# Experts' first steps woven later beside the next batch's projection and norm

## The chip, the core and the metric

The kernel runs on one core of a Trainium2 chip. The metric is the device time of one execution in microseconds; the lower the better. The median of three runs before the change is 4088.61 us.

## The reference

Eight residual layers over a tensor of 4 x 1024 x 256, each followed by a layernorm: `x = layernorm(x + layer(x))`. Two of them matter here. Both work on one batch element of 1024 tokens at a time.

The last layer is a mixture of experts:

```python
shared = _silu_and_mul(x @ shared_gate_up_w.T) @ shared_down_w.T
shared = shared * sigmoid(x @ shared_gate_w.T)
probs = softmax(x @ gate_w.T)
routing_weights, selected_experts = top_k(probs, 2)
for e in range(8):
    w_e = where(selected_experts == e, routing_weights, 0).sum(-1)
    h = _silu_and_mul(x @ w13[e].T) @ w2[e].T
    combined = combined + w_e[:, None] * h
out = shared + combined
```

The first layer is an attention of 16 heads of 16 columns, with 4 key heads, rms-normed and rotated queries and keys, causal, its scores capped before the softmax:

```python
q = rope(rmsnorm(x @ Wq.T)); k = rope(rmsnorm(x @ Wk.T)); v = x @ Wv.T
att = 50 * tanh((q @ k.T / sqrt(D)) / 50)
y = softmax(att) @ v
```

## The kernel before

**Batches and stages.** `build` (L1947) prepares weights and runs the front of the attention for batch 0, then loops over three batches, and calls `batch` (L2248) once more for the fourth. A pass takes one batch element through the other layers one after the other. In the three looped passes the last stage is woven: `Experts` (L2461) of this batch beside `Front` (L1342) of the next. The fourth pass has the experts alone.

**The order.** Every engine gets one instruction stream, written as Python generators that yield a stamp before each piece of work. `weave` (L190) runs the pieces of both programs in order of their stamps, on each engine by itself. A stamp only decides the order of the instructions; each engine works strictly in that order and waits on semaphores. `stamps` (L196) is a piecewise linear map. `Experts` numbers its steps, `self.order`, and stamps step i with `pace(i / len(self.order))`; for `Front` the pace is the identity.

**The experts' steps** are 119. First the router's matmuls and the turning of the logits ("route", "turn"); then, for each of 12 steps (six packages of weights, two halves of 512 tokens), two or three units. A unit n has a gate side "g" and an up side "u" on TensorE, six matmuls each of 128 rows and 512 columns (L2643; high and low parts of both factors make three products, twice for the two halves of the contraction). ScalarE takes the tanh of the gate side (L2705), VectorE multiplies (`opening`, L2776, and one step later `gate`, L2795) and casts the high part (L133, called in `high`), GpSimd subtracts it to give the low part (L2728). Unit 5 is a small one, whose gate and up share one side, so that its "u" is empty on TensorE. After each step but the first come the four down products "d" of the step before (L2664), into the same two banks of PSUM; VectorE adds them to X (L2813). VectorE makes the router's shares (`route_shares`, L2745) with unit 1 and picks the two experts (`route_pick`, L2753) with units 2 and 3. Ahead of g5 the gates are turned (L2610) and ScalarE copies them (L2696); SyncE stores them and loads them back as shares. SyncE loads each next package of weights (`load_up`, L2448) when the last unit that reads the buffer is done.

The list begins: route, turn, g0, u0, g1, u1, g2, u2, g3, u3, g4, u4, gates, g5, u5, d0 (four times), g6, u6, g7, u7, g8, u8, d1 (four times).

**The front's stamps.** `Project` (L895): eight tiles, stamped 0, 1.5, ... 10.5 (ScalarE casts L937, GpSimd makes the low part L949, TensorE L916, ScalarE moves the result out L927 to L929). `NormRope` (L953): sums of squares (L999), rotation (L976, L981, L985) of chunks of 3, 3 and 2 tiles from stamps 6, 11.5 and 17 on; the third chunk's rotation is GpSimd's; root (L1025) at 17.6; plus epsilon (L1012) and reciprocal (L1013); normalisation (L989) at 18.8 and 19.4 on VectorE and 22.4 on GpSimd; sums of values (L1056) at 28. `CappedAttention` (L1061): casts of the first heads at 22.2, turning (L1242) of keys at 27.6 and queries at 30.3, then 16 heads of five segments each, segment g stamped 33 + 2.7 g: scores (L1260, L1264), tanh (L1332), exponential (L1339), weighing of values (L1284), with the division (L1146) of the head before.

Of the kernel before, what the change touches and what calls it, by code (L numbers as in the profile page):

```python
# [145 lines left out]
def raw_and_low(nc, c, name, shape):  # L146

    with sbuf(nc, name + "_raw", shape, F32) as raw:
        pass
    return raw, c.enter_context(sbuf(nc, name, shape, FR))  # L150
# [45 lines left out]
def stamps(*points):  # L196

    xs, ys = zip(*points)
    return lambda x: float(np.interp(x, xs, ys))
# [2048 lines left out]
def batch(nc, whole, b, more, x_loaded, dram, out, W, WH, X, XT, Y0, ident, negq, negk, ones, BIAS, diag, NA, e50,  # L2248
# [46 lines left out]
    with Core(nc) as core:  # L2295

        with ExitStack() as c:
            ring = Ring(nc, c, core, scratch)
            if more:
                raw, low = raw_and_low(nc, c, "next_xt", [P, KC, T])  # L2300
                xt_sent = core.sem("next_xt_sent")
                source = dram["xt"][:, :, T:(B + 1) * T]
                xt_loads = [(raw[:, :, :], source[:, :, bass.ds(b * T, T)], xt_sent)]
            else:
                xt_loads = []
            with ExitStack() as c2:
                def sb(name, shape, dt=F32):
                    return c2.enter_context(sbuf(nc, name, shape, dt))
                QK, V = sb("a3qk", [P, NT, 288]), sb("a3v", [P, NT, 32])
                Y, YT = sb("a3y", [P, NT, C]), sb("a3yt", [P, KC, T])  # L2310
                with ExitStack() as c4:
                    SQ = c4.enter_context(sbuf(nc, "a3sq", [P, NT, 288], F32))
                    project_tokens(nc, core, "p3", XT, both("w3"),
                                   [(0, 288, lambda t, a, e: QK[:, t, a:e]),
                                    (288, 320, lambda t, a, e: V[:, t, 0:32])], SQ, xt_loads, fill=ring)
                    norm_rope(nc, core, "r3", QK, SQ, 9, 32, *ROPE[1], True, 3)
                attention(nc, core, "a3", QK, V, Y, (ident, identf, negq), D=32, NH=8, q0=0, k0=256,
                          kv_of=lambda i, u: 0, kper=False, cap=False, scale=1.0 / 16.0,
                          SV=None, U=4)
                close_layer(nc, core, "c6", X, XT, identf, eps, dense(YT, W["w3o"]), light=True,  # L2320
                            turning=(Y, YT, 2))
            given = rows(out, b * NT, NT)
            if more:
                source = dram["x"][:, NT:B * NT, :]
                next_x = (source[:, bass.ds(b * NT, NT), :], x_loaded)
                moe = Experts(nc, c, core, "h3", ring, X, XT, identf, both("wr"), W["idx"][:, :], eps,
                              scratch["gates"], given, next_x, stamps((0.0, 0.0), (0.22, 38.0), (1.0, 228.0),
                                                                       (1.2, 300.0)), True)
                ahead = Front(nc, c, core, "next", raw, low, (xt_sent, 16), both("w0qkv"), Y0,
                              (ident, identf, negk), e50, ROPE[0], lambda s: s)  # L2330
                with nc.Block() as block:
                    @block.sync
                    def _(sp):
                        weave(moe.sync(sp))

                    @block.tensor
                    def _(pe):
                        weave(moe.tensor(pe), ahead.tensor(pe))

                    @block.vector  # L2340
                    def _(dve):
                        weave(moe.vector(dve), ahead.vector(dve))

                    @block.scalar
                    def _(act):
                        weave(moe.scalar(act), ahead.scalar(act))

                    @block.gpsimd
                    def _(pool):
                        weave(moe.gpsimd(pool), ahead.gpsimd(pool))  # L2350
            else:
                moe = Experts(nc, c, core, "h3", ring, X, XT, identf, both("wr"), W["idx"][:, :], eps,
                              scratch["gates"], given, None, lambda s: s, False)
                with nc.Block() as block:  # L2354
                    @block.sync
                    def _(sp):
                        weave(moe.sync(sp))

                    @block.tensor
                    def _(pe):  # L2360
                        weave(moe.tensor(pe))

                    @block.vector
                    def _(dve):
                        weave(moe.vector(dve))

                    @block.scalar
                    def _(act):
                        weave(moe.scalar(act))

                    @block.gpsimd
                    def _(pool):
                        weave(moe.gpsimd(pool))
# [578 lines left out]
```

## Time and profile before

| | |
|---|---|
| median of three runs | 4088.61 us (4086.57 to 4095.01) |
| the profiled execution | 4090.05 us |
| its span | 4088.3 us |
| TensorE busy | 3628.5 us (89%), 32526 matmuls |
| VectorE busy | 2350.7 us (57%) |
| ScalarE busy | 1946.6 us (48%) |
| GpSimd busy | 983.4 us (24%) |
| granted TensorE clock, mean | 0.969 |
| woven stages, router's first matmul | 889.7, 1902.3 and 2912.2 us |

The span runs from the first to the last instruction of the execution. A busy time is the time in which an engine has an instruction under way; matmuls overlap, so that their single durations add up to more. The granted clock is a share of TensorE's full 2.4 GHz. Times in the trace are microseconds from the span's start. A row of the windows view has a stretch of the span and its length, then the busy microseconds (and, in brackets, the instructions) of TensorE's matmuls, its weight loads, VectorE, ScalarE and GpSimd, then the mean granted clock, the DMA engines' busy share and the GB/s moved. In a timeline "x4" says that four such instructions are merged, and square brackets hold the engine's idle time ahead of the row and what ended it.

### The profile page before, as it was taken

What the parts mean: (1) busy time and instruction counts of PE and PEld (TensorE: products, weight loads), DVE (VectorE), ACT (ScalarE), POOL (GpSimd) and SP (SyncE); (2) the same over time, 40 slices, a digit from 0 to 9 for tenths busy, and PEclk for the clock granted to TensorE, in tenths of its full rate; (3) what the DMA queues carried; (4) which work ended last, traced back from release to release, by engine and by line L of the source; (5) the groups of instructions that cost most, each with busy time, mean ns of one, the idle gap of its engine ahead of it and who ended that gap; (6) DMA issues with size and microseconds to landing.
All of it is one profiled execution on the core that took longest, in us unless ns stands there. A gap on an engine that the chain in (4) does not pass through costs nothing. (4 is left out here: it accounts for less than half of the span.)

```text
span 4088.3 us, 84716 instructions
## 1 busy us (share of the span) xinstructions
PE 3628.5 (89%) x32526; PEld 2735.4 (67%) x32526; DVE 2350.7 (57%) x5487; ACT 1946.6 (48%) x3116; POOL 983.4 (24%) x1701
## 2 busy tenths in 40 slices
PE   5789998998979998898897999889899799888998
PEld 3468666776657766676665786567676577656776
DVE  6554586655436458665543645856544355585656
ACT  5952356344664336534566432653456642364421
POOL 4502132313210213221321021422232001242212
PEclk7999999998989999999998999999999899999999
DMA  5620000101212000100221200010021120001012
GB/s 186 238 83 32 6 2 4 52 1 55 82 40 85 24 1 2 53 3 1 71 68 48 93 6 1 2 55 1 1 94 50 42 93 6 1 2 45 2 58 95
DMA packets 59505, 182.55 MB, mean 45 GB/s; under 512 B 8534, under 2 KB 10328, under 8 KB 54520
## 3 DMA queue, kind: packets, MB, share of 16 engines
q1 hardware_dynamic: 59128, 177.43, 12.1%
q8 instruction: 248, 4.06, 0.4%
q14 instruction: 129, 1.06, 0.1%
HBM read 148.44 MB, written 28.97 MB: 43 GB/s over the span
## 5 line engine op out<-in xcount | busy, mean ns | idle before, releaser
L788 DVE TENSOR_REDUCE a_MX<-a_S 128x1 f32<-128x512 f32 (+2 forms) x864 | 445.5, 552 | 68.1 <-PE a_S L599 55.6
L732 ACT ACTIVATE a_P<-a_S 128x1024 f32<-128x1024 f32 (+1 forms) x360 | 333.1, 939 | 290.4 <-PE a_S L572 289.9
L1332 ACT ACTIVATE next_a_P<-next_bank 128x1024 f32<-128x1024 f32 (+1 forms) x240 | 225.3, 939 | 238.9 <-PE next_bank L1260 197.9
L595 PE MATMUL a_S<-a_KT,a_QT 96*128 96x512 bf16 (+2 forms) x864 | 284.8, 332 | 42.3 <-DVE a_MX L788 39.7
L572 PE MATMUL a_S<-a_QT,a_KT 99*128 99x128 bf16 (+6 forms) x1680 | 283.2, 276 | 3.8 <-ACT a_P L732 2.6
L2728 POOL TENSOR_TENSOR h_hl<-h_g,h_hh 128x512 fp32r<-128x512 f32 (+1 forms) x102 | 131.1, 1286 | 451.9 <-DVE h_hh L133 451.9
L1339 ACT ACTIVATE next_a_P<-next_a_P 128x1024 f32<-128x1024 f32 (+1 forms) x240 | 231.4, 966 | 0.0
L635 PE MATMUL a_O<-a_P,a_Vh 128*32 128x128 f32 (+1 forms) x5184 | 224.6, 276 | 4.4 <-POOL a_P L336 3.0
L336 POOL TENSOR_SCALAR_AFFINE_SELECT a_P<-a_P 128x128 f32<-128x128 f32 (+2 forms) x360 | 126.3, 363 | 365.2 <-ACT a_P L732 342.8
L1284 PE MATMUL next_bank<-next_a_P,next_a_Vh 128*32 128x128 f32 x3456 | 150.8, 290 | 55.6 <-ACT next_a_P L1339 39.4
L635 PEld LDWEIGHTS a_O<-a_P,a_Vh 128*32 128x32 f32 (+1 forms) x5184 | 182.0, 118 | 24.2 <-issue 11.4
L572 PEld LDWEIGHTS a_S<-a_QT,a_KT 99*128 99x128 bf16 (+1 forms) x1680 | 134.8, 98 | 78.0 <-issue 16.2
L2776 DVE SCALAR_TENSOR_TENSOR h_g<-h_g,h_pg 128x512 f32<-128x512 f32 (+1 forms) x102 | 70.1, 687 | 190.2 <-ACT h_g L2705 189.8
L595 PEld LDWEIGHTS a_S<-a_KT,a_QT 96*128 96x128 bf16 x864 | 83.4, 97 | 140.4 <-DVE a_MX L788 93.2
L100 PE MATMUL a_S<-h_w0qkv 128*128 128x384 f32 x714 | 171.1, 366 | 3.3 <-PEq L210 2.2
L1538 ACT ACTIVATE c_rs<-c_mv,eps 128x1 f32<-128x1 f32 x168 | 49.4, 294 | 245.3 <-DVE c_mv L1502 242.4
L1260 PE MATMUL next_bank<-next_a_QT,next_a_KT 128*128 128x128 bf16 (+2 forms) x864 | 160.1, 282 | 0.0
L1284 PEld LDWEIGHTS next_bank<-next_a_P,next_a_Vh 128*32 128x32 f32 x3456 | 84.0, 112 | 95.2 <-ACT next_a_P L1339 46.8
L1501 DVE BATCH_NORM_STATS2 c_st<-c_ps 128x6 f32<-128x256 f32 x120 | 51.8, 432 | 147.7 <-PE c_ps L1452 147.7
L100 PEld LDWEIGHTS a_S<-h_w0qkv 128*128 128x128 f32 x714 | 120.1, 190 | 10.6 <-issue 4.7
L599 PE MATMUL a_S<-negqb,ident 128*128 128x128 bf16 x576 | 126.9, 220 | 0.0
L1642 POOL TENSOR_TENSOR f1hl<-f_g,f1hh 128x512 fp32r<-128x512 f32 x48 | 62.0, 1291 | 227.7 <-DVE f1hh L133 227.7
(1155 smaller groups left out, 10389.7 us busy)
## 6 DMA issues: line engine op xcount, KB each, us to landing
h_shares<-gates SPq DMA_DIRECT2D x48, 256.0 KB, 4.4
f3uph<-cut_wup_h SPq DMA_DIRECT2D x12, 768.0 KB, 6.3
f3upl<-cut_wup_l SPq DMA_DIRECT2D x12, 768.0 KB, 7.7
f_w0f<-tern_w0f SPq DMA_DIRECT2D x6, 1024.0 KB, 6.2
f3dnh<-cut_wdn_h SPq DMA_DIRECT2D x15, 384.0 KB, 3.3
f3dnl<-cut_wdn_l SPq DMA_DIRECT2D x15, 384.0 KB, 3.9
X<-in_x SPq DMA_DIRECT2D x8, 512.0 KB, 3.6
out_tokens<-X SPq DMA_DIRECT2D x8, 512.0 KB, 2.6
```

Source lines behind the costliest of these rows:

```text
L100: self.nc.tensor.matmul(bank[:, 0:w.shape[2]], w[:, 0, 0:P], w[:, 1, :], start=True, stop=True, skip_group_check=True)
L572: last = nc.tensor.matmul(dst, KT[0:r, u if kper else 0, j, kb * P:(kb + 1) * P], QT[0:r, u, j, qb * P:(qb + w) * P], start=first, stop=en ...
L595: last = nc.tensor.matmul(dst, QT[0:ROWS, u, 0, qb * P:(qb + 1) * P], KT[0:ROWS, u if kper else 0, 0, a * P:e * P], start=True, stop=(e <= ...
L599: last = nc.tensor.matmul(dst[:, (e - a - 1) * P:(e - a) * P], ident[:, :], negq[:, :], start=False, stop=True, skip_group_check=True)
L635: last = nc.tensor.matmul(O[gr * GW:(gr + 1) * GW, sl * P:(sl + 1) * P], v, p, start=(s == 0 and r == 0), stop=True, skip_group_check=True)
L732: nc.scalar.activation(Pb[(u * NS + s) % NPB][:, 0:w], src[:, 0:w], ACT.Exp, scale=50.0 if cap else scale).then_inc(exp_done, 1)
L788: nc.vector.tensor_reduce(MX[:, qb, (a // 4):(a // 4) + 1], S1[(u * NC + ci) % 2][:, 0:(e - a) * P], AX.X, ALU.max).then_inc(mx_taken, 1)
L1260: last = nc.tensor.matmul(dst, self.KT[:, n // 4 % 2, kb * P:(kb + 1) * P], self.QT[:, n % 2, qb * P:(qb + w) * P], start=True, stop=qb != kb,
L1284: last = nc.tensor.matmul(self.O[gr * self.GW:(gr + 1) * self.GW, sl * P:(sl + 1) * P], self.Vh[:, n // 4 % 2, kb, :], self.Pb[g % self.NP ...
L1332: nc.scalar.activation(self.Pb[g % self.NPB][:, 0:w], self.Sp[g % 2][:, 0:w], ACT.Tanh, scale=0.25 / 50.0).then_inc(self.tanh_done, 1)
L1339: nc.scalar.activation(p, p, ACT.Exp, scale=50.0).then_inc(self.exp_done, 1)
L2728: self.nc.gpsimd.tensor_tensor(self.H[1][k % 2][0:r, j, :], self.G[n % self.SLOTS][0:r, :], f32(self.H[0][k % 2][0:r, j, :]), ALU.subtract ...
```

## The change

One point of the experts' pace in the woven stage moves. Of their steps, 10 in 100 are stamped up to 38, where 22 in 100 were; the rest, 90 in 100 in place of 78, lie evenly from 38 to 228. Nothing else is touched: the same instructions are issued, in another order.

```diff
                 moe = Experts(nc, c, core, "h3", ring, X, XT, identf, both("wr"), W["idx"][:, :], eps,
-                              scratch["gates"], given, next_x, stamps((0.0, 0.0), (0.22, 38.0), (1.0, 228.0),
-                                                                       (1.2, 300.0)), True)
+                              scratch["gates"], given, next_x, stamps((0.0, 0.0), (0.1, 38.0), (1.0, 228.0), (1.2, 300.0)), True)
```

## Rows read from the trace of the kernel before

**Rows 1.** Windows view: first woven stage, other fronts; stretch, length, engines' busy us

```profile
889.70:962.70 73.00, 54.57 (x289) 43.30 (x289) 42.92 (x80) 20.96 (x49) 28.46 (x48) 0.81 0.13 44
962.70:1188.30 225.60, 214.11 (x2227) 157.95 (x2226) 111.10 (x240) 141.66 (x168) 58.94 (x82) 1.00 0.16 52
1188.30:1217.70 29.40, 16.11 (x192) 9.59 (x190) 6.81 (x28) 24.53 (x32) 0.00 (x0) 0.69 0.21 72
1902.30:1972.70 70.40, 52.00 (x288) 40.59 (x288) 42.88 (x80) 20.85 (x49) 28.49 (x48) 0.85 0.15 46
2912.20:2981.30 69.10, 52.81 (x289) 40.71 (x290) 43.06 (x80) 20.86 (x49) 28.39 (x48) 0.85 0.14 47
```

**Rows 2.** Waits of TensorE in the first front: total, times, longest, in us

```profile
PE h_pg L2610 <- DVE h_g L2795: 4.4, 1, 4.4
PE h_pg L2664 <- DVE h_g L2776: 4.1, 1, 4.1
```

**Rows 3.** Timeline of TensorE: start, duration, line, output<-inputs, shape

```profile
902.90 0.39 PE L2643 MATMUL h_pu<-XTh,f3uph 128*128 128x512 f32 x1
...
904.30 0.34 PE L916 MATMUL next_bank<-h_w0qkv,next_p_xh 128*128 128x384 f32 x1
...
967.52 0.36 PE L2664 MATMUL h_pg<-f3dnh,h_hh 128*128 128x256 f32 x1 [1.81 <-issue]
...
969.74 0.39 PE L1260 MATMUL next_bank<-next_a_QT,next_a_KT 128*128 128x512 bf16 x1
```

**Rows 4.** Timeline of ScalarE in the first front

```profile
903.75 0.23 ACT L929 ACTIVATE next_v<-next_bank 128x64 f32<-128x64 f32 x1
...
933.89 0.59 ACT L2696 ACTIVATE h_shares<-h_pu 8x512 f32<-8x512 f32 x1 [0.27 <-PE h_pu L2610]
```

**Rows 5.** VectorE's groups in the first front: count, busy us, mean ns

```profile
L2795 DVE TENSOR_TENSOR h_g<-h_g,h_pu 128x512 f32<-128x512 f32 x6 | 4.1, 686 | 2.1 <-PE h_pu L2643 2.0
...
L976 DVE TENSOR_TENSOR next_rot<-next_qk,sinw 128x384 f32<-128x384 f32 (+1 forms) x8 | 3.7, 468 | 0.2
L981 DVE TENSOR_TENSOR next_qk<-next_qk,cosw 128x768 f32<-128x768 f32 (+1 forms) x4 | 3.5, 868 | 0.1
L999 DVE TENSOR_REDUCE next_r_rms<-next_sq 128x60 f32<-128x960 f32 (+1 forms) x3 | 3.1, 1034 | 0.0
...
L985 DVE TENSOR_TENSOR next_qk<-next_qk,next_rot 128x960 f32<-128x960 f32 x2 | 2.3, 1158 | 0.1
```

**Rows 6.** Timeline of VectorE in the first front

```profile
917.82 0.42 DVE L133 CAST h_hh<-h_g 128x512 fp32r<-128x512 f32 x1
...
921.02 1.15 DVE L976 TENSOR_TENSOR next_rot<-next_qk,sinw 128x384 f32<-128x384 f32 x2
...
936.15 1.25 DVE L1012 TENSOR_SCALAR next_r_rms<-next_r_rms 128x160 f32<-128x160 f32 x1 [3.89 <-ACT next_r_rms L1025]
...
938.62 2.92 DVE L989 TENSOR_TENSOR next_qk<-next_qk,next_r_rms 128x960 f32<-128x960 f32 x2
```

**Rows 7.** Timeline of GpSimd in the first front

```profile
933.63 2.31 POOL L976 TENSOR_TENSOR next_rot<-next_qk,sinw 128x256 f32<-128x256 f32 x4
...
937.93 1.53 POOL L985 TENSOR_TENSOR next_qk<-next_qk,next_rot 128x640 f32<-128x640 f32 x1
...
945.16 1.28 POOL L989 TENSOR_TENSOR next_qk<-next_qk,next_r_rms 128x640 f32<-128x640 f32 x1
```

**Rows 8.** Timelines of three engines in the kernel's very first front

```profile
10.80 0.72 ACT L937 ACTIVATE first_p_xh<-first_xt_raw 128x256 fp32r<-128x256 f32 x2 [8.70 <-DMA first_xt_raw<-in_xt]
...
33.67 0.24 DVE L1012 TENSOR_SCALAR first_r_rms<-first_r_rms 128x160 f32<-128x160 f32 x1 [0.40 <-ACT first_r_rms L1025]
...
38.12 1.28 POOL L989 TENSOR_TENSOR first_qk<-first_qk,first_r_rms 128x640 f32<-128x640 f32 x1
```

**Rows 9.** The page's sixth part, DMA issues: size, us to landing

```profile
f3upl<-cut_wup_l SPq DMA_DIRECT2D x12, 768.0 KB, 7.7
```

**Rows 10.** Windows view, projections of the very first front

```profile
14.00:28.00 14.00, 9.75 (x44) 7.51 (x42) 8.80 (x13) 8.83 (x30) 6.02 (x14) 1.00 1.07 360
```

## The prediction

> **What bounds the kernel now.** Three of the four passes over a batch end in a woven stage, in which the experts of this batch and the front of the next batch's attention share every engine. The change touches this stage alone. I first cut the first woven stage with the windows view [rows 1]. From the router's first matmul to the first score matmul of the capped heads, 73.0 us, TensorE is busy 54.6 us, and its granted clock averages 0.81, so parts ran at 1.2 GHz instead of 2.4. I call this the front. In the heads, the 225.6 us behind it, TensorE is busy 214.1 us at a clock of 1.00, while VectorE has 111, ScalarE 142 and GpSimd 59 us: TensorE is the bound. In the 29.4 us tail ScalarE is busy 24.5 us, and is the bound. The second and third stage have fronts of 70.4 and 69.1 us at a clock of 0.85; the mean of the three is 70.8.
>
> The view of waits says why the front is loose. TensorE waits 4.4 us for the gate of unit 4 and 4.1 us ahead of the first down product [rows 2]: VectorE is then busy with sums, rotations and normalisation.
>
> **What moves.** The experts have 119 steps; step i is stamped pace(i/119). Before, stamps are 1.45 apart up to stamp 38 and 2.05 behind it; after, 3.19 and 1.77. The front's own stamps stay, the first scores at 33. Stamps only order each engine's instructions. So 23 steps stood ahead of the first scores on TensorE and 11 stand there now. Twelve go behind: u4, the turning of the gates, g5, u5 (empty), the four down products of step 0, g6, u6, g7, u7. Nothing is added or left out. Stamps at the very end hardly move, and the tail keeps its order: costed at nothing.
>
> **Term 1, the work handed to the heads.** A side (six matmuls of 512 columns) takes 1.40 us at full clock, from 902.90 to 904.30; 18 down matmuls take 2.22, from 967.52 to 969.74 [rows 3]. Six sides make 8.4, the 36 down matmuls 4.4, and the gates' eight transposes, half as wide, at most 0.12 each, 1.0. With some 0.2 for changes between kinds this is **+14.0 us** a stage, at full price since the heads have TensorE as their bound. The openings, gates and casts that go with it find VectorE half idle. GpSimd's splits go too.
>
> **Term 2, the shorter front.** Followed engine by engine, from the stage's start:
> - The third tile was moved out by 903.98, 14.3 us in [rows 4]. Its projection no longer has g0 (1.4 us at the full clock, up to 2.8 at the low one that held there) and the turning of the logits ahead of it: now about 11.
> - VectorE's norm up to the last sums is 3.1 + 3.7 + 3.5 + 2.3 = 12.6 us [rows 5]. Of the experts' work, which filled VectorE between these before, two openings and one gate at 0.7 each stay ahead of the last sums; the later openings and gates, the casts, the shares and both of the router's picks (cast and pick: 3.2 us, from 917.82 to 921.02 [rows 6]) now come behind. 12.6 + 2.1 and 0.8 for gaps make 15.5 us. I add 2 us since the first opening now stands ahead of the last addition of chunk 0 and waits for a tanh that waits for g0, and 1 us for contention. Last sums at 29.5.
> - The root stood behind two copies of the gates, which waited for TensorE to turn them and ended at 934.48; its result was there at 936.15 [rows 4, 6]. That queue goes; table load and root take 1.6. Root at 31.1, against 46.4.
> - From the root to the end of GpSimd's normalisation it took 10.3 us, up to 946.44 [rows 7]. Now GpSimd's rotation (from 933.63 to 939.46 before) is cut in two by the split of unit 0, which waits for VectorE's cast behind gate 1. I take the root, 2.5 from there to VectorE's normalisation, half of its 2.9, gate and cast 1.1 [rows 6], then the split 1.3, the rest of the rotation 3.7, GpSimd's normalisation 1.3 [rows 7]: 42.4.
> - Casts, stacks, turning and first scores took 16.3 us. Still one expert side stands ahead of each turning, at a clock likely low: 15.4. First scores at 57.8.
>
> That is 15.2 less than the first front, but part of this is its low clock, which the other two have less of (70.8 on the mean). I take **-13.8 us**. Bounds: nothing, if the experts had always been in the shadow of the norm; and 28, since the very first front of the kernel, with only the preparation woven in, took 28.6 us from its first cast to GpSimd's normalisation [rows 8], where this one needs 56.7 from the stage's start.
>
> **Term 3, the waits that follow the work.** Turning the gates needs both picks and gate 4; their first down product needs gate 5. In the front these waits were 4.4 and 4.1 [rows 2]. Now they stand between the first segments of head 0, TensorE's queue in order behind them: the scores of segment 2 and through them ScalarE's tanh. VectorE is freer, but has the second pick to do there [rows 6]. I take 1.7 + 1.1 = **+2.8 us**; the ends are 0 and 8.5.
>
> On SyncE's queue the loads of the third package, the storing of the gates and the first shares go some 15 us later [rows 9]. The package is first read by unit 12, with six units of two sides each and a dozen segments in between, and lands in 7.7 us: nothing. The shares keep their place relative to their unit.
>
> **Sum.** -13.8 + 14.0 + 2.8 = +3.0 a stage, three stages: +9.0. The profiled execution took 4090.05 us (span 4088.3), 1.4 above the median of 4088.61; on the median the sum is **4097.6 us**.
>
> **A rule on the ports.** VectorE's addition of epsilon took 0.24 us in the very first front [rows 8] and 1.25 in the woven one, where it began inside GpSimd's rotation [rows 6, 7]. After the change the rotations of the two engines overlap. The Trainium skill, "SBUF — State Buffer", section "Who interferes with whom", says that a VectorE instruction with two SBUF inputs contends with GpSimd's reads, one blocking the other. By that rule one such block of 1 us, the size that these rows show, or more would go on top of my front each stage, some 3 in all.
>
> **Rivals.**
> 1. *The front stays long* (20 in 100). VectorE waits for openings 0 and 1 behind a slow projection, and GpSimd's half rotation for the cast: last sums near 34, first scores past 61.5. For it: openings now stand ahead of norm work. Against: both tanhs come from matmuls that are ready early. Then +7 a stage, +21: 4109.6. It decides from a front of 61 us on.
> 2. *The front shrinks far more* (15 in 100). The very first front needed 28.6 us from its first cast to GpSimd's normalisation [rows 8]; I gave 42.4 from the stage's start. If 7 us of my allowances are not needed, -4 a stage: 4076.6, faster.
> 3. *An exact trade* (12 in 100). The change then does nothing it could be seen by: the gates' waits are covered by work of segments, or the front is 3 us shorter than I say: 4088.6.
> 4. *The clock* (8 in 100). TensorE's work in the front falls from 41 to 27 us at full clock. Before, the clock already fell after stretches with little work, to 0.81 on the mean of the first stage's front [rows 1]. Were all of it at 1.2 GHz, 54 us and some 12 of waits make a front of 66, and +12 a stage: 4124.6. Against: in the very first front the clock was 1.00 from 14 to 28 us, under projections alone [rows 10]. The Trainium skill, "TensorE: Matmul & The Clock Gate", section "HAM oscillation — how this bites in real kernels", describes this mechanism: waits between short bursts of matmuls put the engine back to its low clock again and again.
>
> **Chances.** The forecast gets 45 in 100, its own range 4089 to 4107 (0 to +6 a stage). About 0.2%, 8 us, is what a measurement of this kernel can tell from no change, so no change reaches from 4080.4 to 4096.8. Of the 45, 25 lie above and 20 within. Slower: 25 + 20 + 8 = 53. Within: 20 + 12 + 3 of rival 2 = 35. Faster: 12. The range of 4079 to 4114 leaves out rival 4, most of rival 2 and the top of rival 1.
>
> **What would show it.** First scores 57 to 58 us after the router's first matmul in each stage, in place of 70.8; the root at 31 with no gate copies ahead of it; the heads longer by 16 to 17 us (from 225.6 to about 242) with the clock at 1.00; waits of 1 to 2 us at the turning of the gates and the first down product; the tail at 29 us. A front below 53 or heads longer by under 12 would make it wrong on the fast side; a front over 61, or a low clock in the first segments, on the slow side.

## The result, and the profile after it

The changed kernel takes 4129.63 us (median of four runs, 4126.39 to 4130.33) against 4087.59 for the kernel before (four runs, 4083.26 to 4095.01): a ratio of 1.0100, 95% interval 1.0087 to 1.0112. It is slower by 42 us where +9 was forecast, and above the top of the range, 4114.

The lines of code move up by one behind the diff: L2643 of before is L2642 now, L2664 is L2663, L2610 is L2609, L2776 is L2775, L2795 is L2794. The windows of the three woven stages, columns as in [rows 1]:

```profile
892.30:949.10 56.80, 36.04 (x203) 26.02 (x205) 32.52 (x61) 17.14 (x43) 25.29 (x45) 0.79 0.00 1
949.10:1202.00 252.90, 230.30 (x2283) 171.54 (x2310) 122.66 (x264) 144.64 (x174) 63.74 (x86) 0.99 0.18 59
1202.00:1229.90 27.90, 14.29 (x189) 8.48 (x190) 5.65 (x24) 24.53 (x32) 0.00 (x0) 0.78 0.22 76
1913.80:1973.10 59.30, 36.01 (x205) 27.53 (x206) 32.89 (x61) 17.15 (x43) 24.65 (x45) 0.77 0.00 1
2937.40:2994.20 56.80, 36.40 (x205) 26.37 (x206) 32.21 (x60) 17.15 (x43) 24.99 (x44) 0.76 0.00 1
```

The fronts take 56.8, 59.3 and 56.8 us, on the mean 57.6: the forecast of 57.8 holds. The loss is in the second row. The heads take 252.9 us where [rows 1] has 225.6. The row here ends 1.4 us later in the order of work than that of before: up to the end of the last score matmuls it is 251.6 against 225.7, +25.9, and the tail is unchanged at 29 us, as forecast. Between the first scores and the last matmul of the tail lie 280.5, 280.4 and 281.2 us, where the kernel before has 255.0, 255.4 and 254.8. The forecast was 14.0 + 2.8 = +16.8; it is +25.6, the same in all three stages. TensorE is busy 16.2 us longer in the heads (230.30 against 214.11); the rest is idle time.

**One side more than counted.** The section on the kernel before calls unit 5 small, with nothing on TensorE for its up side, and the forecast counts six sides. The trace of the kernel before has both sides of unit 5 between the turning of the gates (L2610) and the first down product (L2664), six matmuls each; "h_pg" is the gate side and "h_pu" the up side:

```profile
932.79 1.06 PE L2610 MATMUL h_pu<-s_identf,h_gt 128*8 128x128 f32 x4
933.76 0.77 PE L2643 MATMUL h_pg<-XTh,f3uph 128*128 128x512 f32 x1
...
936.46 0.52 PE L2643 MATMUL h_pu<-XTh,f3uph 128*128 128x512 f32 x1
936.82 0.39 PE L2643 MATMUL h_pu<-XTl,f3uph 128*128 128x512 f32 x1
...
942.28 0.55 PE L2664 MATMUL h_pg<-f3dnh,h_hh 128*128 128x256 f32 x1 [4.15 <-DVE h_g L2776]
```

The small units of the woven stages are 8 and 11. So seven sides went behind the first scores, 9.8 us, and the work handed over is 9.8 + 4.4 + 1.0 = 15.2 us a stage at its plain price, 1.4 more than forecast. Of the +25.6, what follows the work is 10.4 us, where 2.8 was forecast.

What TensorE waits for in the heads after (total us, times, longest):

```profile
PE next_bank L1284 <- DVE next_a_OT L1136: 5.8, 7, 2.3
PE h_pg L2642 <- DVE h_g L2775: 5.4, 7, 1.1
PE h_pg L2663 <- issue: 3.6, 4, 1.1
PE h_pg L2663 <- DVE h_g L2775: 2.3, 2, 1.2
PE h_pg L2609 <- DVE h_g L2794: 1.5, 1, 1.5
PE h_pg L2663 <- DVE h_g L2794: 0.5, 1, 0.5
```

and in the heads before:

```profile
PE next_bank L1284 <- DVE next_a_OT L1136: 5.3, 7, 0.8
PE h_pg L2643 <- DVE h_g L2776: 2.3, 4, 0.7
PE h_pg L2664 <- issue: 1.8, 1, 1.8
PE h_pg L2664 <- DVE h_g L2776: 1.1, 1, 1.1
PE h_pg L2664 <- DVE h_g L2795: 0.9, 1, 0.9
```

The two waits that the forecast named are there and nearly of its size: 1.5 at the turning of the gates (1.7 forecast), and at the first down product 1.2, one of the two in the fourth row (1.1 forecast). But the list is longer by more than these: waits for an opening ahead of a side go from four to seven, and waits ahead of down products from 3.8 us to 6.4. In all it is 19.1 us against 11.4, +7.7. A further piece is the clock: over the heads it was 1.00 in each stage before and 0.99 after, the difference being one stretch of low clock in head 3, which by its length and level cost TensorE about 1.7 us a stage (an estimate). Work, waits and low clock make 15.2 + 7.7 + 1.7 = 24.6 of the 25.6 us.

The front, engine by engine. ScalarE moved the third tile out at 902.42, 10.1 us in (11 forecast):

```profile
902.42 0.23 ACT L929 ACTIVATE next_v<-next_bank 128x64 f32<-128x64 f32 x1
```

VectorE ended its norm at 920.81, 28.5 in, had the root's result at 921.21, 28.9 in, and stood from 927.49 to 932.72 waiting for GpSimd:

```profile
920.57 0.24 DVE L1006 TENSOR_SCALAR next_r_rms<-next_r_rms 128x160 f32<-128x160 f32 x1
921.21 0.24 DVE L1012 TENSOR_SCALAR next_r_rms<-next_r_rms 128x160 f32<-128x160 f32 x1 [0.40 <-ACT next_r_rms L1025]
...
932.72 0.29 DVE L1122 CAST next_a_Ks<-next_qk 128x256 bf16<-128x256 f32 x1 [5.23 <-POOL next_qk L989]
```

GpSimd's timeline:

```profile
913.90 2.49 POOL L976 TENSOR_TENSOR next_rot<-next_qk,sinw 128x256 f32<-128x256 f32 x3 [2.37 <-ACT next_v L929]
924.92 1.28 POOL L2727 TENSOR_TENSOR h_hl<-h_g,h_hh 128x512 fp32r<-128x512 f32 x1 [8.54 <-DVE h_hh L133]
926.16 0.32 POOL L976 TENSOR_TENSOR next_rot<-next_qk,sinw 128x64 f32<-128x64 f32 x1
...
931.41 1.27 POOL L989 TENSOR_TENSOR next_qk<-next_qk,next_r_rms 128x640 f32<-128x640 f32 x1
```

GpSimd begins the third chunk's rotation at 913.90, and the split of unit 0, which stands between the third and the fourth instruction of that rotation, holds it up for 8.54 us: it waits for VectorE's cast behind gate 1. So GpSimd's normalisation ends at 932.68, 40.4 us in (42.4 forecast). This split sets the front's length. TensorE, meanwhile, has one wait of 9.7 us for an opening that stands behind VectorE's own wait for GpSimd. Its waits in the first front:

```profile
PE h_pg L2642 <- DVE h_g L2775: 11.4, 2, 9.7
PE next_bank L916 <- POOL next_xt L949: 4.3, 5, 1.8
PE h_pu L2642 <- DVE h_g L2794: 3.5, 2, 1.8
```

### The profile page after: what moved, and what is told of

Its sections match the earlier page's. It is cut to its first block and busy times, and to the rows that moved or that the text cites. A ratio compares the mean times of both kernels' runs of the same rounds, so it can differ in the third digit from the quotient of the medians.

```text
span 4124.3 us, 84616 instructions
## 1 busy us (share of the span) xinstructions
PE 3619.0 (88%) x32420; PEld 2729.2 (66%) x32526; DVE 2351.9 (57%) x5487; ACT 1943.5 (47%) x3116; POOL 985.7 (24%) x1701
## 5 line engine op out<-in xcount | busy, mean ns | idle before, releaser
L595 PE MATMUL a_S<-a_KT,a_QT 96*128 96x512 bf16 (+2 forms) x864 | 284.7, 332 | 42.4 <-DVE a_MX L788 39.8
L1284 PE MATMUL next_bank<-next_a_P,next_a_Vh 128*32 128x128 f32 x3456 | 149.5, 288 | 59.3 <-ACT next_a_P L1339 41.7
L572 PEld LDWEIGHTS a_S<-a_QT,a_KT 99*128 99x128 bf16 (+1 forms) x1680 | 134.8, 98 | 78.0 <-issue 16.2
L2775 DVE SCALAR_TENSOR_TENSOR h_g<-h_g,h_pg 128x512 f32<-128x512 f32 (+1 forms) x102 | 70.0, 687 | 196.6 <-ACT h_g L2704 196.4
L1284 PEld LDWEIGHTS next_bank<-next_a_P,next_a_Vh 128*32 128x32 f32 x3456 | 83.3, 112 | 98.6 <-ACT next_a_P L1339 49.5
L2642 PE MATMUL h_pg<-XTh,f3uph 128*128 128x512 f32 x204 | 92.7, 455 | 51.3 <-DVE h_g L2775 51.3
L1260 PE MATMUL next_bank<-next_a_QT,next_a_KT 128*128 128x128 bf16 (+3 forms) x774 | 134.2, 270 | 0.0
L100 PEld LDWEIGHTS a_S<-h_w0qkv 128*128 128x128 f32 x714 | 119.9, 191 | 10.4 <-issue 4.6
```

What stands on the lines that cost most here:

```text
L100: self.nc.tensor.matmul(bank[:, 0:w.shape[2]], w[:, 0, 0:P], w[:, 1, :], start=True, stop=True, skip_group_check=True)
L572: last = nc.tensor.matmul(dst, KT[0:r, u if kper else 0, j, kb * P:(kb + 1) * P], QT[0:r, u, j, qb * P:(qb + w) * P], start=first, stop=en ...
L595: last = nc.tensor.matmul(dst, QT[0:ROWS, u, 0, qb * P:(qb + 1) * P], KT[0:ROWS, u if kper else 0, 0, a * P:e * P], start=True, stop=(e <= ...
L1260: last = nc.tensor.matmul(dst, self.KT[:, n // 4 % 2, kb * P:(kb + 1) * P], self.QT[:, n % 2, qb * P:(qb + w) * P], start=True, stop=qb != kb,
L1284: last = nc.tensor.matmul(self.O[gr * self.GW:(gr + 1) * self.GW, sl * P:(sl + 1) * P], self.Vh[:, n // 4 % 2, kb, :], self.Pb[g % self.NP ...
L2642: last = nc.tensor.matmul((self.pg, self.pu)[side][:, :], w, x, start=(q == 0), stop=(q == len(mms) - 1))
```

## The experiments

The question is why work of 15.2 us at its plain price (9.8 for seven sides, 4.4 for four down products, 1.0 for the gates' turning) made the part behind the first scores 25.6 us longer. Theory A has it in a few special waits at certain places. Theory B has it in the work: each step costs more than its matmuls among segments. All stage figures below are means of the three woven stages; "heads and tail" is from the first scores to the last matmul of the stage. Times were compared with runs of the kernel before on the same chip, whose medians were 4086.1 to 4089.0. Differences to the changed kernel are taken from its 4129.63, measured on another chip; taken against each chip's own kernel before, they come out up to 1.6 us otherwise. In the profiled executions all that lies outside the three woven stages took from 3109 to 3117 us, so a few microseconds between two times say little, and the stage figures say more. The expectations were written with unit 5 taken for small, so their plain work is 1.4 us too low wherever its up side is among the steps that move.

### Is the work's size the bound? Cuts of two products in three

```diff
+            if self.shared and (n in (5, 6, 7) or (n, side) == (4, 1)):
+                mms = mms[::3]
...
+            if self.shared and k == 0:
+                mms = mms[::3]
```

Both of these kernels leave out two of three products of u4, g5, u5, g6, u6, g7, u7 and of the down products of step 0 in the woven stages, 9.4 us of matmuls a stage (the expectations leave out u5 and say 8.5): work that stands in the heads after, and in the front before.

> The changed kernel (4129.6 us) with the twelve moved steps made cheaper: the sides u4, g5, g6, u6, g7, u7 and the four down products of step 0 keep one product in three, which leaves the low parts of both factors out of these steps in the three woven stages. At full clock this takes 6 x 4 x 0.2325 + 24 x 0.12 = 8.5 us of TensorE a stage out of the heads. Theory A (the heads are bound by TensorE, the moved work costs its plain time of 14 us, and the excess over the forecast is waits of the new order): 8.5 us a stage less or a little under, since some waits open where work goes: 4104 to 4110. Theory B (the moved work itself costs 17 to 20 us a stage, in changes between kinds and weight loads): it falls in proportion, 10.5 to 12 a stage: 4094 to 4098.

4123.89 us (4118.68 to 4124.29), 1.0082 [1.0066, 1.0099]: 5.7 us less than the changed kernel, 1.9 a stage. Both theories expected more. The cut work was replaced by waits: in its heads the wait at the turning of the gates is 2.5 us in place of 1.5, and a single wait at the first down product is 2.1 in place of 1.2. The clock over its heads sank to 0.98, too.

> The kernel before (4087 to 4089 us) with the same sides and down products cut to one product in three, which leaves their low parts out; here they stand ahead of the first scores, where TensorE waits for VectorE's norm. Cut where they stand in the changed kernel, the same 8.5 us of matmuls a stage gave 2.8 a stage by the trace (4129.6 to 4123.9). Theory A (in the front this work lies in gaps): 0 to 3 us a stage less, 4079 to 4088. Theory C (the stage is bound by the chain of the experts' steps through the four engines wherever they stand): the same 2 to 3 a stage as in the changed kernel, 4080 to 4083. If TensorE were the bound in the front too: 8.5 a stage, 4063.

4094.86 us (ten runs, 4092.42 to 4096.15), 1.0016 [1.0006, 1.0025]: no gain at all from 28 us of matmuls less, and slower by a little than any of the expectations. By the trace the three stages together are as long as before (977.2 us against 977.7), so the few microseconds more lie outside them. The window of its first front:

```profile
891.90:962.30 70.40, 44.66 (x237) 33.36 (x237) 42.98 (x80) 20.96 (x49) 27.78 (x48) 0.74 0.14 46
```

TensorE is busy 9.9 us less than in [rows 1], and the front is 70.4, 70.4 and 69.3 us long: 70.0 against 70.8. The granted clock sank from 0.81 to 0.74. In the front of before this work was free.

The same cut in the middle of the stage, in both kernels (units 15 to 17 and the down products of step 4, 8.5 us a stage, in heads 4 and 5):

```diff
+            if self.shared and n in (15, 16, 17):
+                mms = mms[::3]
...
+            if self.shared and k == 4:
+                mms = mms[::3]
```

> The price of TensorE's work in the middle of the heads. The kernel before, with units 15, 16 and 17 and the four down products of step 4 (heads 4 and 5) cut to one product in three in the woven stages, which leaves their low parts out: 8.5 us of matmuls a stage. If the heads are bound by TensorE, as the forecast took them: -8 to -9 a stage, 4062 to 4066. If waits take the place of cut work, as they did in heads 0 to 2 of the changed kernel (2.8 of 8.5): 4075 to 4082. In the front the same cut gave nothing.

4072.84 us (4070.48 to 4075.65), 0.9965 [0.9952, 0.9977]: -14.2 us.

> Leaves out two products in three of units 15 to 17 and of the down product of step 4 in the woven stages, 8.5 us of TensorE a stage, in heads 4 and 5 of the changed kernel. The same cut took 14 us off the kernel before. If the heads' price is a general one, it takes the same off here, 4113 to 4118 us. If the changed kernel's heads are bound more by waits than those of before, it takes off under 8: above 4121. If they are bound by TensorE more tightly, over 20: below 4110.

4116.17 us (4113.70 to 4120.74), 1.0076 [1.0060, 1.0093]: -13.5 us. So by the times a microsecond of matmuls inside the steps is worth nothing in the front of before, 0.20 in heads 0 to 2 of the changed kernel (5.7 / 28.2), and in the middle heads 0.53 in the changed kernel and 0.56 in the one before (13.5 and 14.2 / 25.5). By the traces' heads and tail it is 0.38 (280.7 to 277.1, of 9.4), 0.46 (280.7 to 276.8, of 8.5) and 0.69 (255.1 to 249.2, of 8.5) in the last three; the two of the changed kernel are nearer to each other there than by the times. Nowhere is it 1, though TensorE is busy 214.1 of 225.6 us in the heads.

### Is it a place?

Head 3 is the plainest place. It has the same 18 matmuls of sides and 36 of down products as in the kernel before, and takes 20.4 us in the first stage where it took 15.7. The windows there (columns as above):

```profile
1002.00:1005.00 3.00, 2.84 (x29) 1.82 (x28) 1.16 (x3) 1.33 (x2) 1.28 (x1) 1.00 0.00 0
1005.00:1008.40 3.40, 0.68 (x17) 0.41 (x16) 2.23 (x6) 2.97 (x4) 0.00 (x0) 1.00 0.00 0
1008.40:1012.00 3.60, 3.52 (x19) 3.35 (x20) 0.20 (x2) 0.00 (x0) 2.50 (x4) 0.64 0.65 205
1012.00:1015.00 3.00, 3.00 (x38) 2.40 (x37) 1.32 (x4) 1.97 (x2) 0.00 (x0) 0.87 0.75 283
```

The timeline of ScalarE there:

```profile
1003.67 1.02 ACT L1332 ACTIVATE next_a_P<-next_bank 128x1024 f32<-128x1024 f32 x1 [2.98 <-PE next_bank L1260]
1004.59 1.05 ACT L1339 ACTIVATE next_a_P<-next_a_P 128x1024 f32<-128x1024 f32 x1
1005.54 0.58 ACT L2704 ACTIVATE h_g<-h_pg 64x512 f32<-64x512 f32 x1
```

of VectorE:

```profile
1006.14 0.68 DVE L2775 SCALAR_TENSOR_TENSOR h_g<-h_g,h_pg 64x512 f32<-64x512 f32 x1 [1.34 <-ACT h_g L2704]
1006.75 0.41 DVE L1136 TENSOR_TENSOR next_a_OT<-next_bank,next_svt 128x256 f32<-128x256 f32 x1
```

and of TensorE:

```profile
1007.31 0.64 PE L1284 MATMUL next_bank<-next_a_P,next_a_Vh 128*32 128x128 f32 x16 [2.27 <-DVE next_a_OT L1136]
1008.48 0.35 PE L2663 MATMUL h_pg<-f3dnh,h_hh 128*128 128x256 f32 x1 [0.53 <-DVE h_g L2794]
```

Unit 11 is small and has no up side to cover it. ScalarE's tanh of it stands behind a segment's tanh and exponential; VectorE's opening waits for that tanh; the take-out of the head before (L1136) stands behind the opening; and TensorE's weighing (L1284) waits for the take-out, 2.27 us. After 3.4 us in which TensorE was busy 0.68, its granted clock fell to 0.64, so that most of the down products ran at the lower of its two levels. I took two of the links out, in both kernels. First, the take-out one segment earlier:

```diff
             if n:
-                yield self.seg(n, 2)
+                yield self.seg(n, 1)
                 take_out(n - 1)
```

> The changed kernel with VectorE's take_out of each head (L1136) stamped at its segment 1, not 2, so that it stands ahead of an opening that falls between them. In the changed kernel seven of these make TensorE wait 5.8 us in a stage, one of them 2.3 us with a low clock behind it. Theory A: most of the 5.8 us and the low clock's 2 us go, -5 to -8 a stage: 4106 to 4115. Theory B: the waits move elsewhere, TensorE's queue is as long: 4124 to 4130.

4118.10 us (4115.38 to 4120.37), 1.0073 [1.0057, 1.0090]: -11.5. The waits L1284 <- L1136 are gone, 5.8 us a stage, but heads and tail shrink by 3.6 only (280.7 to 277.1), and head 3 still takes 20.1 us.

> The same edit on the kernel before, where take_out makes TensorE wait 5.3 us in seven parts in a stage. Theory A: -3 to -5 a stage, 4072 to 4079. Theory B: nothing, 4083 to 4091. Slower if the early take_out holds up the untangling or openings behind it, since it waits for the last weighing of the head.

4075.41 us (five runs, 4069.91 to 4075.86), 0.9965 [0.9950, 0.9979]: -13.6, faster than both kernels. What TensorE waits for in its heads is the list of before, in the section on the result, without its first row, the 5.3 us of L1136; the other four rows are the same to the tenth. Heads and tail shorten by as much, from 255.1 to 249.5: in the kernel before, these waits, taken away, were worth their full length. Next, the tanh of the small units (8 and 11, where the expectations say 5 and 11) placed with their gate side:

```diff
-            yield self.when(self.place[("u", n)])
+            yield self.when(self.place[("g" if self.small(n) else "u", n)])
             act.wait_ge(self.gate_made, n + 1)
```

> The changed kernel with ScalarE's tanh of the short units (5 and 11 of the woven stages, whose up side is empty) stamped with their gate side. In the changed kernel, after g11, ScalarE does the tanh and the exponential of segment 3.1 first, TensorE runs dry at the down products of step 2, and its clock falls: head 3 takes 20.4 us where it took 15.7 with the same steps in it. If that order on ScalarE is the cause, head 3 comes down by 3 to 5 us, head 0 (unit 5) by 0 to 1: 9 to 18 us over three stages, 4111 to 4121. If head 3 is long for another reason: 4124 to 4131.

4123.49 us (4121.01 to 4127.45), 1.0087 [1.0071, 1.0104]: -6.1, less than expected. Head 3 shrinks from 20.4 to 17.5 us and keeps the full clock, but is still 1.8 longer than in the kernel before. Both edits together:

```diff
+            yield self.when(self.place[("g" if self.small(n) else "u", n)])
...
+                yield self.seg(n, 1)
```

> The same with take_out at segment 1 too, which alone gave -11.5 us (4118.1) on the changed kernel but left head 3 at 20.1 us. If these are two waits of their own, the gains add: 4098 to 4109. If one hid the other: no better than the better of the two, 4111 to 4119.

4116.80 us (4110.98 to 4121.40), 1.0077 [1.0060, 1.0094]: by the time, hardly better than the take-out alone. By the trace heads and tail are 274.9 us, against 277.1 and 278.8 with one of the edits.

> Both edits on the kernel before. Its unit 11 has no segment between its two stamps, and its unit 5 stands in the front, so the tanh edit hardly moves anything there: 4070 to 4080, as with take_out alone (4075.4).

4073.79 us (six runs, 4069.93 to 4076.99), 0.9967 [0.9955, 0.9980], the fastest complete kernel here. The gap between the last two is 43.0 us; between the changed kernel and the one before it was 42.0. The waits are real, but mending them helps both kernels alike and explains nothing of the difference between them.

The next expectation puts 3.9 us of head 0 down to more than its work; the list of waits in the section on the result shows 2.7 us there, the waits of 1.5 and 1.2 us. There VectorE does the router's second pick ahead of opening 4. The picks one unit earlier, into time in which VectorE waits for GpSimd:

```diff
-                elif n in (2, 3):
-                    route_pick(n - 2)
+                if n in ((1, 2) if self.shared else (2, 3)):
+                    route_pick(n - 1 if self.shared else n - 2)
```

> The router's two picks come one unit earlier on VectorE, into the front's stretch where it idles. If head 0's 3.9 us come from the second pick ahead of opening 4, two or three of them go: 2 to 3 us a stage, 4121 to 4124 us. If TensorE waits for ScalarE's tanh and the order of the sides in any case, under 1 us a stage: 4127 to 4130.

4135.23 us (4131.13 to 4136.45), 1.0116 [1.0099, 1.0133]: no gain, rather 5.6 more, which neither branch expected. Heads and tail stay at 280.3, the front grows to 59.0. The pick was not the cause.

### Is it the order in the rest of the stage?

The changed kernel's front, with the steps behind it caught up with the order of before by stamp 57.5:

```diff
-stamps((0.0, 0.0), (0.1, 38.0), (1.0, 228.0), (1.2, 300.0))
+stamps((0.0, 0.0), (0.0841, 31.9), (0.0924, 33.1), (0.3, 57.5), (1.0, 228.0), (1.2, 300.0))
```

> The front of the changed kernel (11 steps ahead of the first scores), then all that is behind caught up between stamps 33 and 57.5, and from there on the very order of the kernel before. Theory A: the front stays at 57.6 us, the moved work costs its 14 us, and only waits of the first two heads remain, the rest of the heads waits as before: +4 to +7 a stage over the kernel before, 4100 to 4109. Theory B: the work costs the same wherever it stands in the heads: +12 a stage, 4122 to 4130.

4122.86 us (4120.09 to 4124.01), 1.0085 [1.0068, 1.0102]. From head 2 on, the second stage runs 9.4 us behind the kernel before and stays there to within 0.1 up to head 14: once the order is the same, so is the pace. Heads 0 and 1 alone took 21.1, 22.9 and 24.2 us more in the three stages for the 15.2 of work. The clock tells these three apart: over the first 52 us behind the first scores it was 1.00, 0.97 and 0.95. That is what theory B expected. So the surcharge is paid wherever the handed work is put, early or spread out.

The control: the kernel before, its steps between stamps 57 and 212 placed 1.35 (half a segment) later against the segments, with nothing handed over:

```diff
-(0.22, 38.0), (1.0, 228.0)
+(0.22, 38.0), (0.3, 58.85), (0.93, 212.3), (1.0, 228.0)
```

> The kernel before with nothing moved across the first scores and as many steps in the heads, but the experts' steps between stamps 57 and 212 stamped 1.35 later, half a segment: the same work meets the heads' segments at another place. Theory A (the excess of the changed kernel is waits that depend on where a step falls between segments): the time moves by some us a stage, either way, 4078 to 4100, and the waits at openings, down products and take_out change with it. Theory B (work costs its time and its changes between kinds): same as before, 4084 to 4092.

4093.53 us (ten runs, 4092.73 to 4100.84), 1.0017 [1.0007, 1.0026]; heads and tail 256.5 against 255.1, the front 69.3 against 70.8. The three stages together are as long as before (977.5 us against 977.7), and the clock over the heads was 0.99 in the first and third, 1.00 in the second, whose heads and tail are 255.6 against 255.4. This one shift of the alignment of steps and segments is worth no more than 1 or 2 us a stage.

### How much, as a function of what is handed over

```diff
-(0.1, 38.0)
+(0.16, 38.0)
```

and likewise with 0.14, 0.12, 0.08 and 0.06.

> Half of the change: 16 in 100 of the steps up to stamp 38, so that some 16 to 17 steps stand ahead of the first scores where 23 and 11 stood. If what is moved has one price, half of the 42 us: 4105 to 4112. If the loss is in waits that depend on the place of each step (theory A), anywhere from 4090 to 4130. If the front's shortening has used up its use early (the norm alone is its floor), less than half: 4092 to 4105.

> 0.14: 10.1 us of plain work go behind the first scores. At the price of 1.55 the heads and tail take 255.1 + 15.7 = 271 us; at that of 0.10 (1.85) 274; at that of the forecast 268. The front lies between the 60.4 of 0.12 and the 68.3 of 0.16.

> 0.12 in place of 0.10. If the time goes smoothly with the work handed over, near 4128 us, since 0.16 gave 4122 and 0.10 gave 4130. If 0.10 has an unlucky alignment of steps and segments, over 8 us lower: below 4120.

> 0.08: two sides more than at 0.10 go behind the first scores, 16.6 us of plain work against the kernel before. At the price of 1.55 first scores to the end of the stage take 255.1 + 25.7 = 281 us; at that of 0.10 (1.85) 286; at the price of the forecast (16.6 + 2.8) 274.5. The front lies between the 46.7 of 0.06 and the 57.6 of 0.10.

> 0.06 in place of 0.10: about 5 more steps, some 5 us of TensorE, go behind the first scores, and the front can hardly shrink further, since the chain over the norm sets it. If the loss is the work that lost its cover, 4140 to 4147 us. If 0.10 is an unlucky alignment, 4130 or below.

| share | steps ahead | plain work handed over | front | heads and tail | growth per us handed | TensorE's waits in the heads | lost to low clock there | time, ratio |
|---|---|---|---|---|---|---|---|---|
| 0.22 (before) | 23 | 0 | 70.8 | 255.1 | | 11.4 | 0 | |
| 0.16 | 17 | 7.8 | 68.3 | 266.9 | 1.52 | 12.6 | 3.1 | 4122.18, 1.0081 [1.0063, 1.0098] |
| 0.14 | 15 | 10.0 | 65.7 | 269.7 | 1.46 | 15.1 | 0 | 4123.10, 1.0088 [1.0071, 1.0105] |
| 0.12 | 13 | 12.8 | 60.4 | 273.0 | 1.40 | 13.2 | 2.2 | 4118.28, 1.0075 [1.0058, 1.0092] |
| 0.10 (the change) | 11 | 15.2 | 57.6 | 280.7 | 1.68 | 19.4 | 1.7 | 4129.63, 1.0100 [1.0087, 1.0112] |
| caught up | 11 | 15.2 | 58.3 | 278.0 | 1.51 | 17.0 | 1.7 | 4122.86, 1.0085 [1.0068, 1.0102] |
| 0.08 | 9 | 18.0 | 54.9 | 284.8 | 1.65 | 19.2 | 1.9 | 4129.83, 1.0100 [1.0083, 1.0117] |
| 0.06 | 7 | 20.8 | 46.7 | 286.1 | 1.49 | 18.4 | 0.9 | 4114.36, 1.0069 [1.0053, 1.0086] |

The plain work counts both sides of unit 5. What is lost to low clock is an estimate: the length of the heads times what the mean granted clock lacks to 1. In every row the work, the growth of the waits over 11.4 and this loss make all of the growth of heads and tail but 2.3 us at most. The waits are means of the three stages. How they divide differs: at 0.16 more than half of what is paid above the work goes with the clock, at 0.14 nothing.

Every point pays 1.4 us or more in the heads for each microsecond of plain work. At 0.16 one price for what is moved did not give half of the loss, as expected, but four fifths, since the front shrank by 2.5 us only. At 0.14 the price worked out from other points held (269.7, expected 271). At 0.08 it did not (284.8, expected 281); with the side of unit 5 counted, 1.8 of these 3.8 us stay. At 0.10 and 0.08 some 3 us a stage more are paid than the price of the points 0.12 to 0.16, about 1.46 per us, gives. I expected 0.06 to be the slowest if the work were the cause, since I thought that the front could not shrink further. It is the fastest of the five, and not by its heads, which are the longest of all, but by its front. GpSimd in it:

```profile
913.14 3.72 POOL L976 TENSOR_TENSOR next_rot<-next_qk,sinw 128x256 f32<-128x256 f32 x4 [2.37 <-ACT next_v L929]
916.93 1.82 POOL L981 TENSOR_TENSOR next_qk<-next_qk,cosw 128x512 f32<-128x512 f32 x2
...
923.26 1.28 POOL L989 TENSOR_TENSOR next_qk<-next_qk,next_r_rms 128x640 f32<-128x640 f32 x1
```

The split of unit 0 no longer stands inside the rotation, nor ahead of the normalisation, which ends 32.4 us in where the changed kernel's ends at 40.4. At 0.08 it stands one place further on, behind the normalisation and ahead of the stacks of the first keys (L1198), and holds these up:

```profile
932.50 1.26 POOL L2727 TENSOR_TENSOR h_hl<-h_g,h_hh 128x512 fp32r<-128x512 f32 x1 [4.42 <-DVE h_hh L133]
933.72 0.42 POOL L1198 TENSOR_TENSOR next_a_RQ<-next_qk,next_a_Ks 128x128 f32<-128x128 f32 x1
```

These stacks begin 41.3 us in at 0.08 and 33.1 at 0.06, and from there to the first scores both take 13.6 us. Of these 8.2 us some 5 are this split, which holds GpSimd up after its normalisation has ended 35.5 us in; the other 3 are the normalisation, which ends earlier at 0.06. From 0.08 to 0.06 the front falls by 8.2 us for 2.8 of work; from 0.22 to 0.16 it fell by 2.5 for 7.8.

The other direction, more steps in the front (0.28), with the earlier take-out:

```diff
+                yield self.seg(n, 1)
...
+(0.28, 38.0)
```

> The other direction, with take_out at segment 1 (which gave 4075.4 on the kernel before): 28 in 100 of the steps up to stamp 38, 29 ahead of the first scores, less work in the heads. If each step in the heads costs more than it lengthens the front, faster than 4075: 4055 to 4070. If the front is by now as full as the heads, with waits of its own, slower: 4078 to 4095.

4094.33 us (ten runs, 4092.55 to 4099.79), 1.0015 [1.0006, 1.0025], 19 us over the same kernel at 0.22. Some 5.8 us of plain work (the gate side of unit 8, which is small, and four down products) came into the front, which grew from 69.5 to 82.5, and left the heads, which shrank by 4.4 with the tail (249.5 to 245.2), 0.75 per us. The price is thus no constant of a step: steps that leave the heads of before give back 0.75 per us, steps that come in on top of them cost 1.40 or more. The split at 0.22 stands where the two meet.

## Why the prediction was wrong

**Term 2, the shorter front, was right.** -13.2 us against -13.8; first scores at 56.8 in the first stage, for which 57.8 was worked out. Of its steps, the third tile, the last sums, the root and GpSimd's end came within 2.2 us (10.1, 28.5, 28.9 and 40.4 against 11, 29.5, 31.1 and 42.4). The root came earlier than forecast as its table load, at 915.10, lay in ScalarE's wait.

**Term 1, the work, lacked one side.** "Six sides make 8.4" took u5 for empty; seven moved, and the work is 15.2 us where 14.0 was forecast. TensorE's busy time in the heads grew by 16.2. And "at full price since the heads have TensorE as their bound" was no price for moved steps. The cuts in the middle heads show that matmuls in a step are worth about 0.55 of themselves; the seven ways of placing show that whole steps added to those heads cost 1.40 to 1.68 of theirs.

**Term 3 is the step that failed.** "I take 1.7 + 1.1 = +2.8 us; the ends are 0 and 8.5" named two waits, and both came at about that size. What follows the work measured 25.6 - 15.2 = 10.4 us, above even the upper end. I had priced the two waits that the front had [rows 2] and costed every other step moved as matmuls alone, at the full clock. The traces show what came in their place: TensorE's waits in the heads grew by 7.7 us (19.1 against 11.4), 2.7 of them at the two places named and 5.0 at others, openings and later down products above all, and some 1.7 us went with the clock in head 3. Why the waits grew is read from the order and not shown by a run: each step among segments is a chain through three engines whose links stand in their queues behind tanh, exponential and division of the segments, and more such chains in the same heads make new waits, not only longer ones. Of the 10.4, by the price of the points 0.12 to 0.16, some 7 are a general surcharge. The other 3 or so are particular to 0.10 and 0.08. Head 3, with its small unit and the fallen clock, is one piece: it is 4.7 us longer with the same matmuls, 2.9 went when its tanh was moved, but only 2.0 a stage arrived in the time. The rest is open: no run isolates it, and the pick in head 0, which I suspected, was not it. Nor do the runs divide the general surcharge among the handoffs, for a wait taken away in one place came back in part in another (cut_after, takeout_after).

**The rivals.** 1 and 2 did not happen: the front was neither long nor far shorter. The mechanism in rival 2, a front that needs much less, exists (46.7 us at 0.06), but only once the split of unit 0 stands behind GpSimd's rotation, normalisation and first stacks; my own working of term 2 had it inside the rotation. 3, the exact trade, fell with term 3. 4, the clock, gave nearly the time measured (4124.6) by a long front that did not occur: the front's granted clock was 0.79, 0.77 and 0.76, lower than the 0.81 and 0.85 of before, yet the front was as short as forecast, since its length is GpSimd's chain and not TensorE's work. The Trainium skill, "TensorE: Matmul & The Clock Gate", section "HAM oscillation — how this bites in real kernels", describes bursts with waits between them that put the clock back; these rows and head 3 agree that it happens, and the runs show that it cost little where another engine set the end. The stages lost 9.3, 13.8 and 14.0 us, and the sum of the three is the loss of the kernel: 37 against 36.0 in the span.

**The range** ended at 4114 since I let term 3's upper end stand alone, at 8.5, without asking what other edits of this kind in the same stretch would make of it. There was a sign: the heads' 225.6 us held 11.4 us of waits in fourteen places, for steps that were already interleaved at one or two a segment. The missing side alone, 1.4 us a stage, would have moved the forecast by 4 us and not out of its range.

## What to carry to other kernels

Work that lies in the shadow of another engine's chain is free, and taking it out gives nothing (28 us of matmuls cut: 0 gained). Before moving it into a stretch in which TensorE is nearly always busy, price it not by its matmuls but by what a whole step there costs with its handoffs, here 1.4 to 1.7 us per microsecond; a neighbouring setting of the same knob shows that price, and two of them show how far it varies. And look for the single instruction in an in-order queue that holds the chain up: here GpSimd's chain ended 8 us earlier once one split no longer stood in it; a take-out placed one segment earlier was worth 13.6 us in the kernel.

## What the hardware showed beside it

**Contention of VectorE and GpSimd.** The forecast took the addition of epsilon (1.25 us in [rows 6]) for such a block, and by the rule it quotes feared one more of 1 us a stage where the rotations overlap. The addition has one input tensor, so it is not a case of the rule for two inputs; it took 0.24 at 921.21, as GpSimd stood waiting. Of the overlapping rotations, VectorE's pair at 913.76 took 1.55 us where the pair in [rows 6] took 1.15. Blocks of 1 us stand elsewhere, in both kernels: in each of the router's two picks (1.30 us at 918.40 and 1.27 at 925.57 in the kernel before), where a VectorE instruction with two inputs began inside a split of GpSimd. VectorE in the first stage after, in the second pick:

```profile
948.90 1.28 DVE L2756 TENSOR_TENSOR h_e<-h_e,h_rm 128x64 f32<-128x64 f32 x1
```

and GpSimd in the same stretch:

```profile
948.81 1.28 POOL L2727 TENSOR_TENSOR h_hl<-h_g,h_hh 128x512 fp32r<-128x512 f32 x1 [6.59 <-DVE h_hh L133]
```

The comparison of the same line and shape took 0.22 us at 938.35. The Trainium skill, "SBUF — State Buffer", section "Who interferes with whom", says that a VectorE instruction with two SBUF inputs contends with a GpSimd instruction that reads SBUF, and that the shared port pair is an exclusive lock. The two ends here, 950.18 and 950.09, agree. The picks moved behind the norm, and their blocks went with them.

**The clock and short stretches without work.** In head 3 the granted clock was 1.00 while TensorE waited, and 0.64 in the 3.6 us of dense matmuls behind it; down matmuls of 128x256 came 0.12 us apart around 1008.90 and 0.21 apart in the timeline from 1009.58 on, at the lower of the two levels. The price of a wait is thus not only its length, and is found behind it.
